# Strip attention in two halves of four heads, both batches' projections ahead of it, and weights in two packs

### Which function is being tuned?

```python
x = x + attn(layernorm(x), sink_bias, Wq, bq, Wk, bk, Wv, bv, Wo, bo)   # x: (2, 256, 128)
x = x + xattn(layernorm(x), ctx, ctx, Wq2, Wk2, Wv2, Wo2)               # ctx: (2, 512, 128)
x = x + ffn(layernorm(x), router, gate_up, down)                         # 8 experts, top 2
# attn: 8 heads of 16, 2 key/value heads, causal window of 32 keys, a sink in the denominator
mask = (j <= i) & (j > i - 32)
scores = where(mask, q @ k.T / sqrt(16), FP16_MIN)
m = maximum(scores.max(-1), sink_bias)
e = exp(scores - m)
out = (e / (e.sum(-1) + exp(sink_bias - m))) @ v
# xattn: 16 heads of 8, softmax over 512 context keys
```

### Which lines change?

The strip attention goes by halves of four heads. The expanded keys have four copies; each serves head h in rows 0 to 63 and head h + 4 in rows 64 to 127, so expansion takes 4 operations a batch in place of 8, and a scores matmul works on 64 rows, the two halves writing different banks. Maxima, exponentials, division and transposes are issued for each half. The key and query projections of both batches, the context keys and the values of batch 0 are issued before the first strip, the values of batch 1 after its scores. The weights of the first attention come in two packs: `w1` as the first DMA of ScalarE's queue, `wv1` (values, output) as the second of SyncE's. ScalarE's copies of the high key parts (`high_parts`) move from after `turn1(0)` to after `softmax1(2, 1)`, the exponentials of tile 2's second half. The query parts are split in one more operation, and SyncE's waits follow; the order of its DMAs stays. The diff, cut to its core:

```diff
-HB = (4, 3)
+HB = (4, 2)
+NHALF = 4
...
-PACK1 = dict(ident=P, wq=P, wk=P, wv=P, bq=1, bk=1, sink=1, head=H1, wo=P, bv=P, bo=D)
+PACK1 = dict(ident=P, wq=P, wk=P, bq=1, bk=1, sink=1, head=NHALF)
+PACKV = dict(wv=P, bv=P, wo=P, bo=D)
...
+        kexp = spare[:, 0:NHALF * T].rearrange("p (h t) -> p h t", h=NHALF)
...
-        USES = ([("q1", 0), ("o1", 0), ("y1", 0), ("q1", 1), ("o1", 1), ("y1", 1), ("v1", 1), ("xn2", 0), ("q2", 0), ("o1", 2), ("y1", 2)]
...
+        USES = ([("q1", 0), ("q1", 1), ("o1", 0), ("y1", 0), ("o1", 1), ("y1", 1), ("xn2", 0), ("q2", 0), ("o1", 2), ("y1", 2)]
...
+        s1_bank = lambda t: 2 * (t % 2)
+        s1_at = lambda t, h: (s1_bank(t) + h // HB[t % 2], h % HB[t % 2] * STRIP[t % 2])
+        turn_bank = lambda t, r: ((0, 1), (2, 3), (6, 3), (4, 5))[t][r]
...
+            act.dma_start(w1[:, :], pack1).then_inc(d_w1, 16)
             act.dma_start(ctx_sb[:, :], ctxT).then_inc(d_ctx, 16)
             act.dma_start(w2[:, :], pack2).then_inc(d_w2, 16)
...
-            softmax1(0)
+            first_turned(0)
+            keys1(0)
+            first_turned(1)
             context_keys()
-            softmax1(1)
+            keys1(1)
+            softmax1(0, 0)
+            softmax1(0, 1)
+            softmax1(1, 0)
             pT1_half(0)
+            softmax1(1, 1)
             turn1(0)
-            high_parts()
+            context_values(0)
             pT1_half(1)
             turn1(1)
-            context_values()
+            context_values(1)
+            softmax1(2, 0)
             single("xn2", 0)
             single("q2", 0)
-            softmax1(2)
-            softmax1(3)
+            softmax1(2, 1)
+            high_parts()
+            softmax1(3, 0)
+            softmax1(3, 1)
             pT1_half(2)
             turn1(2)
...
+            def maxima1(t, r):
+
...
+                hs = slice(NHALF * r, NHALF * (r + 1))
+                banks = NHALF // HB[k]
...
+                dve.wait_ge(s1_ps, 2 * t + r + 1)
+                link(nc.vector.tensor_reduce(rmax1[:, t, hs].rearrange("p (b h) -> p b h", b=banks),
+                                             ps[:, b0:b0 + banks, 0:HB[k] * STRIP[k]].rearrange("p b (h j) -> p b h j", h=HB[k]), AX.X, ALU.max))
+                nc.vector.tensor_scalar(negm1[:, t, hs], rmax1[:, t, hs], wcol("sink"), -1.0, ALU.max, ALU.mult).then_inc(negm1_ready, 1)
...
-            maxima1(0)
+            dve.wait_ge(d_w1, 16)
+            queries1(0)
+            spread_keys(0)
+            context_keys()
+            dve.wait_ge(vzeroed, 2)
+            dve.wait_ge(d_wv, 16)
+            spread_values(0)
+            maxima1(0, 0)
+            maxima1(0, 1)
+            queries1(1)
             spread_keys(1)
-            maxima1(1)
-            context_keys()
-            normalise_p(0)
+            maxima1(1, 0)
+            maxima1(1, 1)
+            normalise_p(0, 0)
+            normalise_p(0, 1)
+            spread_values(1)
             pT1_half(0)
-            normalise_p(1)
+            normalise_p(1, 0)
+            normalise_p(1, 1)
             residual1(0)
-            queries1(1)
             pT1_half(1)
+            maxima1(2, 0)
+            maxima1(2, 1)
             residual1(1)
             dve.wait_ge(m7_read, use["y1", 1] + 1)
             moments(1, x1, tiles_of(0))
-            dve.wait_ge(m7_full, use["v1", 1] + 1)
-            spread_values(1, M7)
             normalise(1, x1, tiles_of(0), 3)
-            maxima1(2)
             single("q2", 0)
...
+            pe.wait_ge(d_w1, 16)
+            first_turned(0)
+            keys1(0)
+            queries1(0)
+            context_keys()
+            first_turned(1)
+            values1(0)
+            keys1(1)
+            queries1(1)
...
+                n = HB[k] * STRIP[k]
+                banks = NHALF // HB[k]
+                for bank in range(s1_bank(t), s1_bank(t) + 2 * banks):
+                    mm(ps[:, bank, 0:n], identb, mask_at[k][:, 0:n], start=True, stop=False)
+                for i in range(banks):
+                    for r in range(2):
+                        half = slice(64 * r, 64 * (r + 1))
+                        last = mm(ps[:, s1_bank(t) + banks * r + i, 0:n].rearrange("p (h j) -> p h j", h=HB[k]), qT[half, t * P:(t + 1) * P],
+                                  kexp[half, i * HB[k]:(i + 1) * HB[k], key0:key0 + STRIP[k]], start=False, stop=True)
+                        if i == banks - 1:
+                            last.then_inc(s1_ps, 1)
...
-            pe.wait_ge(kexp_ready, H1)
             strip_scores(0)
-            pe.wait_ge(kT_ready, B)
+            values1(1)
             strip_scores(1)
-            context_keys()
+            context_values(0)
             strip_transposes(0)
             strip_output(0)
+            strip_scores(2)
+            strip_projection(0)
             strip_transposes(1)
-            queries1(1)
-            context_values()
             strip_output(1)
-            pe.wait_ge(m7_read, use["v1", 1])
-            values1(1, M7).then_inc(m7_full, 1)
-            pe.wait_ge(kexp_ready, B * H1)
-            strip_scores(2, (0,))
+            context_values(1)
+            strip_projection(1)
             single("xn2", 0)
-            strip_scores(2, (1,))
             single("q2", 0)
             strip_scores(3)
...
                 if g >= 2:
                     pe.wait_ge(m2_ready, g - 1)
+                elif g == 1:
+                    pe.wait_ge(p1_ready, 3 * H1 + NHALF)
+                    pe.wait_ge(pT1b_ready, 3)
                 else:
-                    pe.wait_ge(pT1a_ready, 2 + g)
-                    pe.wait_ge(pT1b_ready, 2 + g)
```

More of the change, by code:

```diff
@@ L72, in build @@
     c1, n1 = columns(PACK1)
+    cv, nv = columns(PACKV)
     c2, n2 = columns(PACK2)
@@ L85, in build @@
         w1 = sb("w1", [P, n1])
+        wv1 = sb("wv1", [P, nv])
         w2 = sb("w2", [P, n2])
-        msk = sb("msk", [P, 4 * P + 3 * STRIP[1] + P], bf16)
+        msk = sb("msk", [P, 4 * P + 2 * STRIP[1] + P], bf16)
         ctx_sb = sb("ctx_sb", [P, B * SK])
@@ L158, in build @@
         wcol = lambda name: w1[:, c1[name][0]:c1[name][1]]
+        vcol = lambda name: wv1[:, cv[name][0]:cv[name][1]]
         xcol = lambda name: w2[:, c2[name][0]:c2[name][1]]
         identf = wcol("ident")
-        mask_at = (msk[:, 0:4 * P], msk[:, 4 * P:4 * P + 3 * STRIP[1]])
-        identb = msk[:, 4 * P + 3 * STRIP[1]:]
+        mask_at = (msk[:, 0:4 * P], msk[:, 4 * P:4 * P + 2 * STRIP[1]])
+        identb = msk[:, 4 * P + 2 * STRIP[1]:]
         ps = ctx.enter_context(nc.psum_tensor("ps", [P, 8, 512], fp32))
         psb = lambda b: ps[:, b, :]
-        d_x, d_w1, d_msk, d_ctx, d_w2, d_gu, d_dn = (sem(n) for n in
-                                                     ("d_x", "d_w1", "d_msk", "d_ctx", "d_w2", "d_gu", "d_dn"))
+        d_x, d_w1, d_wv, d_msk, d_ctx, d_w2, d_gu, d_dn = (sem(n) for n in
+                                                           ("d_x", "d_w1", "d_wv", "d_msk", "d_ctx", "d_w2", "d_gu", "d_dn"))
         d_kst = [sem(f"d_kst{u}") for u in range(QUADS)]
@@ L227, in build @@
         Y2_CHUNK, ROUTER_CHUNK = (n for n in sorted(LATE) if LATE[n][0] in ("y2", "router"))
-        USES = ([("q1", 0), ("o1", 0), ("y1", 0), ("q1", 1), ("o1", 1), ("y1", 1), ("v1", 1), ("xn2", 0), ("q2", 0), ("o1", 2), ("y1", 2)]
+        USES = ([("q1", 0), ("q1", 1), ("o1", 0), ("y1", 0), ("o1", 1), ("y1", 1), ("xn2", 0), ("q2", 0), ("o1", 2), ("y1", 2)]
                 + [u for g in range(LAST + 1) for u in uses_at(g)] + [LATE[n] for n in sorted(LATE)])
         use = {u: k for k, u in enumerate(USES)}
[L231 to L234, removed]
+        s1_bank = lambda t: 2 * (t % 2)
+        s1_at = lambda t, h: (s1_bank(t) + h // HB[t % 2], h % HB[t % 2] * STRIP[t % 2])
+        turn_bank = lambda t, r: ((0, 1), (2, 3), (6, 3), (4, 5))[t][r]
+        s2_bank = lambda g: 2 * (g % 2)
+        XNT_BANK, K_BANK, V_BANK, CK_BANK = (6, 5), 4, 6, 2
         M7 = 7
@@ L354, in _, with first_turned, keys1 @@
         def _(act):
+            act.dma_start(w1[:, :], pack1).then_inc(d_w1, 16)
             act.dma_start(ctx_sb[:, :], ctxT).then_inc(d_ctx, 16)
             act.dma_start(w2[:, :], pack2).then_inc(d_w2, 16)
-            for b in range(B):
+            def first_turned(b):
                 act.wait_ge(xnT_ps, b + 1)
                 nc.scalar.activation(xnT[:, 0, b * S:(b + 1) * S], ps[:, XNT_BANK[b], 0:S], ACT.Copy).then_inc(xnT_ready, 1)
-            for b in range(B):
+            def keys1(b):
                 act.wait_ge(kv1_ps, 2 * b + 1)
-                nc.scalar.activation(kT[:, b * S:(b + 1) * S], ps[:, K_BANK[b], 0:S], ACT.Identity, bias=wcol("bk")).then_inc(kT_ready, 1)
+                nc.scalar.activation(kT[:, b * S:(b + 1) * S], ps[:, K_BANK, 0:S], ACT.Identity, bias=wcol("bk")).then_inc(kT_ready, 1)
             def context_keys():
@@ L374, in high_parts, with context_values @@
```

(157 more changed lines are left out.)

81 lines of the change are left out of this document (42 added, 39 removed).

### What does the profiler show before the change?

How to read it: one execution, slowest core, us unless ns; L and a number is a source line. 1 busy time by engine, 2 the same in 40 slices (tenths; PEclk the granted TensorE clock), 3 DMA queues, 4 the chain that set the end, 5 groups by cost and what they waited for, 6 DMA issues and landing times.

```text
span 173.8 us, 3019 instructions
## 1 busy us (share of the span) xinstructions
PE 138.3 (80%) x989; PEld 81.8 (47%) x990; DVE 130.2 (75%) x330; ACT 91.2 (52%) x241; POOL 49.6 (29%) x93
## 2 busy tenths in 40 slices
PE   0178907979479663999999999979999999699973
PEld 0063305864155321233323343545567879479962
DVE  3745985436879788488788788676657999899993
ACT  2011691622870213577687777866955365265530
POOL 8540038001000212021022031332434555164630
PEclk9999975599955855589999999999999999999999
DMA  5998000189850000214000000000000000001001
GB/s 165 341 398 241 0 0 0 17 167 181 157 89 0 0 8 0 38 26 67 5 0 8 6 0 8 6 2 0 4 0 0 0 0 4 0 4 30 0 4 30
DMA packets 7087, 8.71 MB, mean 50 GB/s; under 512 B 664, under 2 KB 4000, under 8 KB 7072
## 3 DMA queue, kind: packets, MB, share of 16 engines
q1 hardware_dynamic: 6784, 7.70, 18.4%
q10 hardware_dynamic: 288, 0.82, 1.3%
HBM read 4.98 MB, written 0.26 MB: 30 GB/s over the span
## 4 chain that ended last, share of the span: by engine, by line
PE 41%; DVE 27%; issue 11%; ACT 9%; POOL 6%; DMA 3%; SPq 0%; DVEq 0%; POOLq 0%; ACTq 0%
PE ps L983 7%; PE ps L971 5%; PE ps L998 4%; PE ps L1017 4%; PE ps L1001 4%; DMA w<-pack 3%; DVE big L724 3%; DVE m L743 3%; ACT pT L443 3%; DVE big L705 3%; DVE xbo L735 3%; PE ps L850 3%; PE ps L859 2%; PE ps L955 2%; DVE xn L522 2%
## 5 line engine op out<-in xcount | busy, mean ns | idle before, releaser
L743 DVE TENSOR_REDUCE m<-ps 128x2 f32<-128x1024 f32 x32 | 38.5, 1219 | 5.9 <-PE ps L955 5.9
L443 ACT ACTIVATE pT<-ps 128x512 f32<-128x512 f32 x64 | 34.7, 598 | 7.2 <-PE ps L971 6.7
L308 POOL TENSOR_TENSOR big<-big 128x256 f32<-128x256 f32 x32 | 25.1, 784 | 31.2 <-DVE big L708 31.2
L998 PE MATMUL ps<-xnT,wexp 128*128 128x256 f32 x64 | 20.2, 397 | 1.7 <-DVE big L705 1.7
L983 PE MATMUL ps<-pT,vaug 128*32 128x256 f32 x256 | 21.2, 403 | 0.0
L467 ACT ACTIVATE big<-ps,bup 128x256 f32<-128x256 f32 x32 | 15.0, 470 | 11.5 <-PE ps L1001 11.2
L971 PE MATMUL ps<-qst,kst 64*128 64x256 bf16 x128 | 18.0, 290 | 1.8 <-ACT pT L443 1.1
L1001 PE MATMUL ps<-xnT,wexp 128*128 128x256 f32 x64 | 19.0, 379 | 0.0
L471 ACT ACTIVATE big<-big 128x256 f32<-128x256 f32 x32 | 13.2, 413 | 10.2 <-DVE big L705 9.7
L1017 PE MATMUL ps<-wexp,big 128*128 128x128 f32 x128 | 17.1, 278 | 1.2 <-DVE xbo L735 1.1
L955 PE MATMUL ps<-kst,qst 64*128 64x512 bf16 x64 | 14.2, 456 | 4.6 <-issue 2.5
(11 more groups left out here) (131 smaller groups left out, 193.0 us busy)
## 6 DMA issues: line engine op xcount, KB each, us to landing
wexp<-gu SPq DMA_DIRECT2D x1, 2048.0 KB, 11.5
kst<-kparts SPq DMA_DIRECT2D x8, 256.0 KB, 5.3
qst<-qparts SPq DMA_DIRECT2D x16, 64.0 KB, 2.4
ctx_sb<-ctxT ACTq DMA_DIRECT2D x1, 512.0 KB, 3.7
w<-pack SPq DMA_DIRECT2D x1, 453.5 KB, 5.8
w<-pack ACTq DMA_DIRECT2D x1, 284.0 KB, 5.1
msk<-maskc SPq DMA_DIRECT2D x1, 280.0 KB, 6.0
xs<-x SPq DMA_DIRECT2D x1, 256.0 KB, 4.4
```

The source lines that it names most:

```text
L308: nc.gpsimd.tensor_tensor(gu3[:, n % 2, :], g1[:, n % 2, :], u3[:, n % 2, :], ALU.mult).then_inc(gu3_ready, 1)
L443: nc.scalar.activation(pT2[:, g % RING, s::2, :], psb(4 + s).rearrange("p (j q) -> p j q", j=2), ACT.Exp, scale=float(HD2) ** -0.5).then_i ...
L743: nc.vector.tensor_reduce(m2[:, qt, 2 * pair:2 * pair + 2], ps[:, s2_bank(g):s2_bank(g) + 2, :], AX.X, ALU.max).then_inc(m2_ready, 1)
L998: mm(ps[:, n % 2, 0:S], gu_sb[:, e, c * P:(c + 1) * P], xnT[:, 2, b * S:(b + 1) * S], start=True, stop=True).then_inc(g_ps, 1)
```

### How long did it take before?

| | |
|---|---|
| median of 3 runs | 176.59 us (174.49 to 178.49) |
| the profiled execution's own time | 175.71 us |
| its span in the trace | 173.8 us |
| PE busy | 138.3 us (80%) |
| DVE busy | 130.2 us (75%) |
| ACT busy | 91.2 us (52%) |
| POOL busy | 49.6 us (29%) |
| chain that ended last | PE 41%, DVE 27%, issue 11%, ACT 9%, POOL 6%, DMA 3% |

### What was predicted before the run?

Up to 60 us a latency chain bounds the kernel, not a full engine; the early gain is lost in a new DMA wait: 176.6 + 7.9 - 1.5 = 183.0. Predicted 182.5 us, range 177.5 to 187.

### Faster or slower?

New time over old: 1.086, so slower.

The kernel after takes 191.07 us, median of 4 runs (190.46 to 191.73), against 176.67 us for the kernel before beside it: a ratio of 1.086, 95% interval 1.075 to 1.097. It is slower by 14.4 us. The forecast was 182.5 us: the right way, but 5.9 us slower than the 176.6 it started from, where 14.4 were measured.

What follows compares the result with a forecast made beforehand.

Steps and rivals of the forecast that it cites:

- the path from the end of the copies to the first row scores: ScalarE's high key copies to TensorE's first row scores: 15.0 us as before, including 10.8 us issuing eight key DMAs, queries behind.
- the gain of the front: Batch 0's strips, before its second layer norm, queries and cross attention: last residual some 5 us earlier, near 32.5 from 37.63.
- the sum of 183.0 us: Whole kernel: 176.6 us before, plus 7.9 for later row scores, minus 1.5 given back by the strips.
- an even larger gain of the front: Rival: front gains over 8 us, copies near 33, stage starts at 45 to 47, kernel about 174; no separate chance given.
- give back 1 to 2 us: Strips of tiles 2 and 3 are further on when row scores start, which returns 1 to 2 us of the delay.
- the key DMAs go faster beside an idle stage: Rival: key DMAs speed up with nothing of the stage beside them; stage starts at 45 to 47, kernel about 174.

### Why was the prediction right in direction and too small?

**The main cause.** The change moved ScalarE's copies of the high key parts behind the queries of batch 0 and the second half of tile 2's softmax: they ended at 48.07 us, where they had ended at 32.64. The eight key DMAs wait for them, the query DMAs stand behind these on the same queue, and the first row scores of the cross attention need both. These began at 63.49 us in place of 47.65, and the rest of the kernel followed: the span grew by the same 15.8 us. With only the copies put back, the kernel took 178.33 us in place of 191.07; with only the copies moved late in the kernel before, it took 191.6 (one run) in place of about 177. That one line is 12.7 of the 14.4 us by the first, and all of it by the second.

**What the prediction had right.** It said that the copies would come late, that the DMAs would hang on them, and that TensorE would wait for these in its program. It took the path from the end of the copies to the first row scores as 15.0 us, from the rows of before. It was 15.4 us after, 15.5 with the copies put back and 15.1 in the kernel before with late copies. That 15.0 fitted so well was in part luck. In before it held a wait of SyncE for the last query part, as the waits of its queue show (what it waited for, then total us, times, longest):

```profile
SPq L258 <- DVE qparts L624: 1.2, 1, 1.2
```

and the row scores began 2.9 us after the first query DMA was issued. In after the queries had long been ready and that wait was gone, but the row scores began 4.1 us after the first query DMA. So the path of after is about 11 us of issue for the eight key DMAs and 4 us until the first queries land behind them; before, the copies had been 1.2 us ahead of what the row scores needed.

**The step that failed: the gain of the front.** The prediction had the last residual of batch 0 some 5 us earlier, near 32.5, ScalarE's part of the queries done at 37, and from this the end of the copies at 40.5. Measured: the residual at 38.28 us against 37.63 in before, ScalarE's query parts at 44.59, and the end of the copies at 48.07, which is 7.6 us beyond the forecast. Of these, 5.8 us are the residual, for which the front gained nothing. The other 1.8 are the way from the residual to ScalarE's query parts: the forecast had 4.5 us for it, it took 6.3, and had taken 5.65 before (37.63 to 43.28 us, the end of this line):

```profile
42.47 0.81 ACT L416 ACTIVATE qparts<-ps 128x768 bf16<-128x768 f32 x1 [1.12 <-PE ps L892]
```

The row scores were then 8.0 us beyond the forecast (63.49 for 55.5), and the kernel 8.1 beyond the sum of 183.0 us, of which the forecast had made 182.5 without a reason. Without any gain of the front, an estimate from the rows of before gives copies that end near 46.8, row scores at 61.8 and a kernel of 190.7 us. The prediction named an even larger gain of the front as its rival, but not that there might be none, which was the case.

The savings had been summed operation by operation, and the new order not followed engine by engine. Some savings exist: the time from the first mask matmul of tile 0 to its first maxima fell from 2.35 us (14.91 to 17.26) to 1.68 (15.62 to 17.30), and the four key expansions of batch 1 took 1.12 us, where eight had taken 2.19. The four of batch 0 took 2.37 us, as long as eight before (2.18); they ran beside operations of GpSimd, but VectorE stood idle for 2.2 us behind them, so this did not set the pace. The Trainium skill (TensorEngine Tiling (Array Packing), Theoretical Speedup) gives up to 2 times for a contraction of 64 rows or less; the scores of both banks of tile 0 took 1.13 us here, and one bank of 128 rows 1.02 before, which agrees: 1.8 times. What ate the savings:

- The context keys came ahead of batch 1's projections and took TensorE 3.62 us at its slow early pace, where they took 1.88 in before at 19.75 us. So the first strip's maxima began at 17.30 us against 17.26: nothing won. In two traces in which TensorE happened to speed up sooner, the context keys took 2.90 and 2.39 us, and these maxima began at 16.52 and 16.11.
- The key parts on GpSimd, early now as well, ran beside the strip's negations on VectorE, which took 0.87 and 1.47 us in place of 0.23. In a kernel with the copies moved to directly behind the context keys, holding the key parts back brought both to 0.23 us and the residual from 37.12 to 35.26, of which some 0.4 us are a quicker start of that trace. This was shown in the trace; the kernel's time did not move measurably (176.32 us beside 176.30 for before).
- The transposes of tile 0 stood behind the context values on TensorE, and these behind VectorE's values of batch 1: they began at 28.93 us, against 26.54 in before, although the first half had been ready at 25.4. Putting them first, in a kernel with the same early copies, moved them to 25.54, but the residual came no earlier (38.78): TensorE's granted clock stayed at 0.50 for some 3.5 us longer, the scores of tile 2 took 2.04 us in place of 1.13, and other work still stood ahead of tile 1's transposes. This is a cause that was seen in the trace and not repaired.

**The term "give back 1 to 2 us"** was the work on the strips of tiles 2 and 3 that would be done during the wait. It gave back nothing: from the first row scores to the last row maxima it took 58.9 us in place of 59.3, and from there to the end 67.2 in place of 66.9. TensorE's transposes of tile 2 stand behind the row scores and have to be made after the wait, ready or not.

**The rivals of the forecast** were that the key DMAs go faster beside an idle stage, or that the front gains over 8 us. Their issue took 11.02 us against 10.77, and the front gained nothing.

**What is left of the rework.** With the copies at their earliest, directly behind the context keys, the kernel took 177.52 us, 0.6% above before (0.2 to 1.1%). The row scores began 0.9 us earlier but the row maxima 1.4 us later, since on VectorE they stand behind the halves of tile 2, and these behind tile 3's maxima; tile 3's scores took 2.50 us at a granted clock of 0.50, and the same form 1.35 at 1.00 for tile 1. How much the rework could give if all these were put right was not measured.

### What carries over to other kernels?

A small operation off the critical path can hold a long serial tail of DMAs. Before moving one, follow its consumers to the first instruction that needs the result, and look what else that instruction waited for; here 2 us of copies carried 15 us, and only 1.2 us of slack stood before them. Where two things share one queue, what is issued first is waited for first: in one run, issuing the queries between the keys alone brought 191.07 down to 182.34 us, 8.7 less. And when an order is reworked, count the gain on the merged programs of all engines, and ask what the time would be if the gain did not come; here the savings of single operations went into half clock, an engine that was held, and instructions placed ahead.

### What did the runs show of the hardware?

**TensorE's early matmuls ran at half pace.** The same form, 6.5 us apart in the trace of after, with the context keys between:

```profile
8.19 1.22 PE L830 MATMUL ps<-xnT,w 128*128 128x256 f32 x2 [0.47 <-ACT xnT L369]
...
10.06 3.62 PE L851 MATMUL ps<-ctx_sb,w 128*128 128x512 f32 x4
...
14.65 0.70 PE L830 MATMUL ps<-xnT,w 128*128 128x256 f32 x2
```

The granted clock in the records is 1.00 for all three, so by that view nothing is seen; only the durations tell. They are those of half clock: another pair of 128x256 fp32 matmuls took 1.22 us at 42.29, where the records grant 0.50. That it was not the input DMAs is seen in the trace with the copies directly behind the context keys: the four value matmuls took 0.61 us there at 12.99 us, and 1.06 at 11.75 in before, with the 16 DMA engines busy throughout in both. A matmul of the context keys took 1061 ns in this trace, 870 and 731 ns on the mean in two others with the same work at the same place (10 us), and 592 ns in before, at 19.75 us. The Trainium skill (TensorE: Matmul & The Clock Gate, What's actually happening) says that the default state is the throttled one and that activity releases it; by that rule the early matmuls are slow in any order, and the trace agrees in the durations, not in the granted clock. In this kernel the context keys, put first, were done at the worst price.

**A VectorE operation on 4 elements a partition can last as long as its neighbour on GpSimd.** The negations of 0.87 and 1.47 us ended at 18.90 and 20.99 us, GpSimd's operations on the key parts at 18.88 and 20.96, 0.02 to 0.03 us ahead. With the key parts held back they took 0.23. The Trainium skill (SBUF — State Buffer, Who interferes with whom) says that VectorE and GpSimd share a pair of ports as an exclusive lock, that `tensor_scalar` can be in a mode which wants it, and that the loser is blocked, not slowed. The two ends agree with that, and holding GpSimd back removed it; which mode the negations were in, no run shows. In before, where the key parts ran later, they were not free either: VectorE's division of tile 0, at 24.65 us beside them, took 1.83 us, and the same form 1.23 at 47.32 with GpSimd idle.
